# Rows through DRAM in one transfer and back by quadrant, in a kernel of pairwise bilinear terms

**Profiler page.** One profiled execution on the slowest core, in us unless ns is written; L12 is line 12 of the kernel. 1 busy time (PEld: TensorE's weight loads), 2 busy tenths in 40 slices (PEclk: granted clock), 3 DMA queues, 4 the chain that ended last, 5 costly groups with the idle time before them and its releaser, 6 DMA issues.

```text
span 1550.7 us, 16405 instructions
## 1 busy us (share of the span) xinstructions
PE 810.6 (52%) x6160; PEld 560.2 (36%) x6160; DVE 594.7 (38%) x607; ACT 207.7 (13%) x460; POOL 498.6 (32%) x516
## 2 busy tenths in 40 slices
PE   2032525356563467545663475734675456635777
PEld 2021313234342344334442353423453344424554
DVE  4143534234351245323442243512454234432454
ACT  2021302002120022001020021200220011200100
POOL 7512322344233324333323442333243323234000
PEclk9975677677785678776786687866787767866889
DMA  4434321221111211121111211112111111111110
GB/s 144 133 104 134 115 71 44 60 68 54 48 59 54 69 54 49 56 68 54 54 48 59 66 55 45 58 56 70 56 47 57 63 55 54 48 60 55 48 37 13
DMA packets 61100, 98.55 MB, mean 64 GB/s; under 512 B 11864, under 2 KB 42336, under 8 KB 60896
## 3 DMA queue, kind: packets, MB, share of 16 engines
q1 hardware_dynamic: 44640, 89.07, 17.0%
q0 software_dynamic: 16384, 8.42, 3.6%
HBM read 76.40 MB, written 21.05 MB: 63 GB/s over the span
## 4 chain that ended last, share of the span: by engine, by line
DMA 66%; PE 15%; issue 9%; DVE 6%; SPq 3%; ACT 1%; DVEq 0%; ACTq 0%
DMA s_rows<-HL 31%; DMA S<-s_rows 29%; PE t_ps L445 5%; PE z_ps L459 5%; DMA out_y<-y 4%; PE mlp_ps L479 2%; DVE prod L678 2%; SPq L287 2%; DVE HL L653 1%; DMA stage<-in_m 1%; PE hot_ps L430 1%; DVE W L648 1%; DVE picked L668 1%; ACT HL L567 1%; PE turn_ps L421 1%
## 5 line engine op out<-in xcount | busy, mean ns | idle before, releaser
L678 DVE TENSOR_TENSOR prod<-t_ps,X 128x1024 f32<-128x1024 f32 (+1 forms) x440 | 506.3, 1172 | 827.0 <-PE t_ps L445 640.8
L390 POOL DMA_INDIRECT E<-in_tbl,idx x512 | 498.4, 974 | 929.5 <-PE turn_ps L421 756.3
L445 PE MATMUL t_ps<-S,W 128*128 128x256 f32 x1680 | 361.8, 353 | 705.4 <-DMA S<-s_rows 543.2
L445 PEld LDWEIGHTS t_ps<-S,W 128*128 128x128 f32 x1680 | 284.8, 236 | 796.9 <-issue 476.6
L459 PE MATMUL z_ps<-prod,picks 128*32 128x256 f32 x3360 | 254.8, 441 | 0.0
L459 PEld LDWEIGHTS z_ps<-prod,picks 128*32 128x32 f32 x3360 | 115.5, 124 | 112.1 <-issue 61.3
L479 PE MATMUL mlp_ps<-z,stage 128*128 128x256 f32 x392 | 149.2, 490 | 2.5 <-ACT h L587 2.4
L564 ACT ACTIVATE X<-turn_ps 128x256 f32<-128x256 f32 x80 | 30.6, 383 | 721.6 <-PE turn_ps L421 677.9
L479 PEld LDWEIGHTS mlp_ps<-z,stage 128*128 128x128 f32 x392 | 85.5, 255 | 11.1 <-ACT h L587 5.6
L430 PE MATMUL hot_ps<-oh,T 128*128 128x256 f32 x256 | 51.3, 330 | 27.1 <-DVE oh L662 21.1
L653 DVE TENSOR_TENSOR HL<-X,HL 128x256 fp32r<-128x256 f32 x80 | 33.9, 425 | 64.5 <-ACT HL L567 64.4
(11 more groups left out here) (33 smaller groups left out, 130.0 us busy)
## 6 DMA issues: line engine op xcount, KB each, us to landing
S<-s_rows SPq DMA_DIRECT2D x80, 512.0 KB
s_rows<-HL SPq DMA_DIRECT2D x160, 128.0 KB
stage<-in_m SPq DMA_DIRECT2D x26, 480.0 KB, 15.1
E<-in_tbl,idx POOLq DMA_INDIRECT x512, 3.4
qp<-qp_rows SPq DMA_DIRECT2D x32, 256.0 KB, 3.4
stage<-in_w SPq DMA_DIRECT2D x1, 1792.0 KB, 8.7
z<-in_hot SPq DMA_DIRECT2D x1, 1024.0 KB, 5.3
dense<-in_dense SPq DMA_DIRECT2D x8, 128.0 KB, 3.7
```

The costliest lines, as they stand in the source:

```text
L390: pool.indirect_dma_start(out=E[:, e % E_RING, bt, s * EMB:(s + 1) * EMB], out_offset=None, in_=tables[f], in_offset=bass.IndirectOffsetOn ...
L445: last = pe.matmul(t_ps[:, (g + par) % 2, a, :], W[:, end - P:end], S[:, S_SLOT[n], a, :], start=True, stop=True)
L678: nc.vector.tensor_tensor(prod[:, g % PROD_RING, 0:size, :], t_ps[:, (g + par) % 2, 0:size, :], X[:, x_slot(m, par), :].unsqueeze(1).broad ...
```

**Timings so far.**

- time, median of 3 (lowest, highest): 1554.91 us (1550.36, 1556.45)
- profiled execution, its time and span: 1552.93 us, 1550.7 us
- busy: TensorE, VectorE, ScalarE, GpSimd: 810.6, 594.7, 207.7, 498.6 us
- TensorE mean granted clock: 0.755 of full
- SyncE's queue waiting for `s_rows<-HL` to land before the load: 601.5 us, 79 times
- TensorE waiting for `S<-s_rows`, 960 to 1145 us (one chunk): 77.4 us, 9 times
- VectorE waiting for TensorE's `t_ps`, whole span: 640.8 us
- `S<-s_rows`, `s_rows<-HL`, size of each issue: 80 x 512 KB, 160 x 128 KB
- VectorE, one-hot columns of one field at the start (two compares): 0.63 us

**Task.**

```python
def reference(dense_ctx, ids, tbl_0, ..., tbl_39, W_top1, b_top1, W_top2, b_top2, W_top3, bilinear):
    # ids (2048, 40); tables of 1,000 to 125,000 rows x 32; bilinear (780, 32, 32)
    e = jnp.stack([tbl_0[ids[:, 0]], ..., tbl_39[ids[:, 39]]], axis=1)
    iidx, jidx = jnp.triu_indices(40, k=1)
    z = jnp.einsum('bpd,pde,bpe->bp', e[:, iidx, :], bilinear, e[:, jidx, :])
    h = jnp.concatenate([z, dense_ctx], axis=1)            # 780 + 16
    h = jnp.maximum(h @ W_top1 + b_top1, 0.0)              # 512
    h = jnp.maximum(h @ W_top2 + b_top2, 0.0)              # 256
    return h @ W_top3
```

**Patch.** A block's `HL` (256 KB) is stored in one transfer over 128 partitions, 2 KB of each, where two transfers of 128 KB stood; the DRAM tensor has another order, and the load into `S` is four transfers of 32 partitions x 4 x 1 KB, where one with a doubled outer dimension stood. At the start the lookups of the first chunk go alternately to `hot_ps` and `mlp_ps`. One-hot columns of all chunks are built on VectorE with compares, where ScalarE built those of chunks 1 to 7 with Abs and Relu. Some blocks are turned one or two steps earlier, and splits at the start are reordered.

```diff
--- before.py
+++ after.py
@@ -101,7 +101,7 @@
 assert SPLIT_BY[-1] + SPLIT_AFTER[-1] == PIECES
 
 
-TURN_STEP = {4: 4, 5: 8, 6: 14, 7: 21, 8: 29, 9: 37}
+TURN_STEP = {4: 3, 5: 7, 6: 12, 7: 19, 8: 27, 9: 36}
 FIRST_TURN_STEP = {3: 2, 4: 7, 5: 12, 6: 17, 7: 23, 8: 30, 9: 38}
 NEXT_TURN_STEP = {0: 40, 1: 49, 2: 51, 3: 53}
 
@@ -174,13 +174,12 @@
         HL = sb("HL", [P, HL_RING, 2, CHUNK], F32R)
         T = sb("T", [P, len(SMALL), QT, 2, P], F32R)
         qp = sb("qp", [P, 2, 2, 2, CHUNK], F16)
-        apart = sb("apart", [P, QT, CHUNK], F16)
         oh = sb("oh", [P, OH_RING, QT, CHUNK], F32R)
         picked = sb("picked", [P, PER, CHUNK])
         prod = sb("prod", [P, PROD_RING, PER, CHUNK])
         z = sb("z", [P, ZT + Z_TWICE, CHUNK])
         stage = sb("stage", [P, ZT * HID1 + H1T * HID2])
-        cols = sb("cols", [P, H1T + 2 * H2T + 2 * QT + 1])
+        cols = sb("cols", [P, H1T + 2 * H2T + QT + 1])
         dense = sb("dense", [P, CHUNK])
         idx = [sb(f"idx{p}", [P, BT * GATHERED * PER], I32) for p in range(2)]
         ident = sb("ident", [P, P])
@@ -191,8 +190,7 @@
 
         b1, b2, w3 = cols[:, 0:H1T], cols[:, H1T:H1T + H2T], cols[:, H1T + H2T:H1T + 2 * H2T]
         first_col = H1T + 2 * H2T
-        q_of, minus_q, way_of = (cols[:, first_col:first_col + QT], cols[:, first_col + QT:first_col + 2 * QT],
-                                 cols[:, first_col + 2 * QT:])
+        q_of, way_of = cols[:, first_col:first_col + QT], cols[:, first_col + QT:]
         pick, place = picks[:, 0:2 * EMB - PER], picks[:, 2 * EMB - PER:]
         w1 = stage[:, 0:ZT * HID1].rearrange("p (t h) -> p t h", t=ZT)
         w2 = stage[:, ZT * HID1:].rearrange("p (t h) -> p t h", t=H1T)
@@ -237,7 +235,6 @@
         tails = sem("tails")
         rows_out = [sem(f"rows_out{s}") for s in range(HL_RING)]
         s_in = [sem(f"s_in{s}") for s in range(S_RING)]
-        apart_done = sem("apart_done")
         oh_built = sem("oh_built")
         oh_used = sem("oh_used")
         masked = sem("masked")
@@ -283,18 +280,18 @@
             def load_s(c, n):
                 slot, ring = S_SLOT[n], n % HL_RING
                 sp.wait_ge(tails, turn_of(c, n) + 1)
-                for part in range(2):
-                    sp.dma_start(t_rows[n, part].rearrange("d a b -> a d b"), HL[:, ring, part, :].bitcast(F32)).then_inc(rows_out[ring], FULL)
-                sp.wait_ge(rows_out[ring], (turn_of(c, n) // HL_RING + 1) * 2 * FULL)
+                sp.dma_start(t_rows[n].rearrange("a d h b -> (a d) (h b)"),
+                             HL[:, ring, :, :].rearrange("p h b -> p (h b)").bitcast(F32)).then_inc(rows_out[ring], FULL)
+                sp.wait_ge(rows_out[ring], (turn_of(c, n) // HL_RING + 1) * FULL)
                 if S_RANK[n]:
                     before = max(m for m in range(n) if S_SLOT[m] == slot)
                     sp.wait_ge(t_ready, c * NG + FIRST[before] + before + 1)
                 elif c:
                     before = max(m for m in range(BLOCKS) if S_SLOT[m] == slot)
                     sp.wait_ge(t_ready, (c - 1) * NG + FIRST[before] + before + 1)
-                sp.dma_start(S[:, slot, :, :].rearrange("p a b -> p (a b)").bitcast(F32),
-                             t_rows[n].rearrange("h d a b -> (h d) (a b)").unsqueeze(0).broadcast_to([2, P // 2, PER * CHUNK])
-                             ).then_inc(s_in[slot], FULL)
+                for quadrant in range(P // EMB):
+                    sp.dma_start(S[quadrant * EMB:(quadrant + 1) * EMB, slot, :, :].bitcast(F32),
+                                 t_rows[n, :, :, quadrant % 2].rearrange("a d b -> d a b")).then_inc(s_in[slot], FULL)
 
             def store_y(c):
                 sp.wait_ge(mlp_kept, (c + 1) * MLP_ITEMS)
@@ -421,13 +418,16 @@
                         last = pe.transpose(turn_ps[:, bt * P:(bt + 1) * P], E[:, e % E_RING, bt, :], ident[:, :])
                 last.then_inc(turned, 1)
 
-            def look_up(c, f, first=False):
+            def look_up(c, f, bank, first=False):
+                k = f // 2
                 if f % 2 == 0 and not first:
-                    pe.wait_ge(masked, mask_of(c, f // 2))
+                    pe.wait_ge(masked, mask_of(c, k))
+                elif f % 2 == 0 and k >= 2:
+                    pe.wait_ge(masked, k - 1)
                 pe.wait_ge(oh_built, look_up_of(c, f) + 1)
                 terms = [(t, part) for t in range(QT) for part in range(2)]
                 for t, part in terms:
-                    last = pe.matmul(hot_ps[:, f % 2 * CHUNK:(f % 2 + 1) * CHUNK], T[:, f, t, part, :], oh[:, f % OH_RING, t, :],
+                    last = pe.matmul(bank[:, f % 2 * CHUNK:(f % 2 + 1) * CHUNK], T[:, f, t, part, :], oh[:, f % OH_RING, t, :],
                                      start=((t, part) == terms[0]), stop=((t, part) == terms[-1]))
                 last.then_inc(oh_used, 1)
 
@@ -437,7 +437,7 @@
                     pe.wait_ge(mul_done, c * NG + g - 1)
                 if m == 0:
                     slot = S_SLOT[n]
-                    pe.wait_ge(s_in[slot], (c * S_USES[slot] + S_RANK[n] + 1) * FULL)
+                    pe.wait_ge(s_in[slot], (c * S_USES[slot] + S_RANK[n] + 1) * (P // EMB) * FULL)
                 if first:
                     pe.wait_ge(weights_split, pieces_of_tile(g, members(g)[-1]))
                 for a in members(g):
@@ -502,7 +502,7 @@
                     for ahead, n in turns_at(step, first, last):
                         turn(c + ahead, n)
                     if step in LOOK_UP_STEP and not last:
-                        look_up(c + 1, LOOK_UP_STEP[step])
+                        look_up(c + 1, LOOK_UP_STEP[step], hot_ps)
                     transform(c, step, par, first)
                     if not first:
                         for n, k in (LAST_PART if last else MLP_PART)[step]:
@@ -541,7 +541,7 @@
             pe.wait_ge(hot_split, 1)
             for b in range(HOT):
                 for f in range(b * PER, (b + 1) * PER):
-                    look_up(0, f, first=(f == 0))
+                    look_up(0, f, hot_ps if f // 2 % 2 == 0 else mlp_ps, first=True)
                 turn(0, b, first=(b == 0))
             turn(0, HOT)
             chunk(0, 0, first=True)
@@ -563,19 +563,8 @@
                 act.wait_ge(turned, turn_of(c, n) + 1)
                 nc.scalar.activation(X[:, x_slot(n, par), :], turn_ps[:, 0:CHUNK], ACT.Copy)
                 if not first:
-                    act.wait_ge(rows_out[ring], (c * (BLOCKS // HL_RING) + n // HL_RING) * 2 * FULL)
+                    act.wait_ge(rows_out[ring], (c * (BLOCKS // HL_RING) + n // HL_RING) * FULL)
                 nc.scalar.activation(HL[:, ring, 0, :], turn_ps[:, 0:CHUNK], ACT.Copy).then_inc(turn_free, 1)
-
-            def build(c, f):
-                if f % 2 == 0:
-                    act.wait_ge(qp_in[f // 2 % 2], (2 * c + f // 4 + 1) * FULL)
-                act.wait_ge(oh_used, look_up_of(c, f) - OH_RING + 1)
-                act.wait_ge(oh_built, look_up_of(c, f))
-                for t in range(QT):
-                    last = nc.scalar.activation(apart[:, t, :], qp[:, f // 2 % 2, 0, f % 2, :], ACT.Abs, bias=minus_q[:, t:t + 1])
-                last.then_inc(apart_done, 1)
-                act.wait_ge(apart_done, look_up_of(c, f) - len(SMALL) + 1)
-                nc.scalar.activation(oh[:, f % OH_RING, :, :], apart[:, :, :], ACT.Relu, bias=1.0, scale=-1.0).then_inc(oh_built, 1)
 
             def keep_z(c, par, Z):
                 act.wait_ge(summed, c * NG + (Z + 1) * ZK)
@@ -617,8 +606,6 @@
                         for n, k in (LAST_PART if last else MLP_PART)[step]:
                             if k == MLP_DEPTH[n] - 1:
                                 keep_mlp(c, n)
-                    if step in BUILD_AFTER and not last:
-                        build(c + 1, BUILD_AFTER[step])
                     if first:
                         for n in range(SPLIT_BY[step], SPLIT_BY[step] + SPLIT_AFTER[step]):
                             split_heads(n)
@@ -626,11 +613,11 @@
             act.wait_ge(hot_in, FULL)
             nc.scalar.activation(T[:, :, :, 0, :], hot_raw, ACT.Copy).then_inc(hot_heads, 1)
             split_heads(0)
-            split_heads(1)
             act.wait_ge(cols_in, FULL)
             keep_turned(0, 0, 0, first=True)
+            split_heads(1)
+            keep_turned(0, 1, 0, first=True)
             split_heads(2)
-            keep_turned(0, 1, 0, first=True)
             split_heads(3)
             keep_turned(0, HOT, 0)
             chunk(0, 0, first=True)
@@ -653,20 +640,20 @@
                 nc.vector.tensor_tensor(HL[:, n % HL_RING, 1, :], X[:, x_slot(n, par), :], HL[:, n % HL_RING, 0, :].bitcast(F32),
                                         ALU.subtract).then_inc(tails, 1)
 
-            def build_first(f):
+            def build(c, f, first=False):
                 if f % 2 == 0:
```

(26 more changed lines are left out.)

**Forecast.** The prediction took SyncE's serial queue of row stores and loads as the bound. Savings of 525 us (seven chunks), 40 (first chunk) and 20 (start), 585 together, took 1555 to 970 us, range 900 to 1090.

**After the run.** Faster: a run takes 46.1% less time than it did.

The changed kernel takes 837.03 us (median of 4, 834.72 to 840.44) against 1554.43 us; the ratio is 0.539 (95% interval 0.537 to 0.541). The predicted 970 us was 133 us too high.

A forecast was written before the change was run, and what follows sets the result against it.

The forecast's parts named there:

- a matter of shape: Row transfers on SyncE's queue: outermost dimensions 2 and 4 keep them slow; with 32 and 128, load 5 us, store 3 us.
- The fixed part of a load: Load into S: some 1.7 us independent of size, given as 12.66 us less 512 KB at 46 GB/s.
- 9 us a block: SyncE's queue: some 9 us needed for each block after the change, against the 18 us of the chain.
- The wait for S in a middle chunk goes: TensorE, middle chunk: of 77.4 us waiting for S in about 182 us, only a few us stay.
- So 105 us of work remain: TensorE, one chunk of about 182 us: 105 us of work left without the 77.4 us wait for S.
- should rise a little: TensorE's granted clock of 0.74: expected to go up slightly, with no size given.
- 525: Seven chunks other than the first: about 75 us saved in each, 525 us together.
- The first [chunk], held by weights too, about 40: First chunk: waits for weights as well as rows, so only about 40 us saved.
- The start, "about 20": Start of the kernel: about 20 us saved where a 9 us store and a 17 us load stood.
- 17 us load: Start of the kernel: a load said to stand there beside a 9 us store, in the saving of about 20 us.
- One-hot columns on VectorE do not bind: VectorE: the columns add 8 x 0.63 = 5 us to its 70 us, which does not limit the kernel.
- The strongest other way: Load: each quadrant on one or two engines, still 12.7 us plus three issues, about 1600 us; slower was given 0.03.

**Why the time fell so much further than predicted.**

The main cause of the measured 837 us is the shape of the two transfers through DRAM, above all the load's. The load's outermost dimension was 2 (a broadcast), and it kept two of the 16 DMA engines busy: share 0.12, 46 GB/s, 12.7 us. The stores' was 4: share 0.25, 84 GB/s. After the change a load alone reached 0.81 and 254 GB/s. With the two transfers of the change put into the kernel before and nothing else, it took 831.2 us against 1553.2. With the load alone spread over 64 partitions it took 943.9 us, with the stores alone spread 1376.7 us, with both 878.5 us. With the load in four transfers of 1 KB pieces that kept the outermost 2, it took 1633.7 us at a share of 0.13, so it is neither the number of transfers nor the size of the pieces. No run takes the load's outermost 2 apart from its broadcast; the stores had no broadcast, and their share went with their 4. A middle chunk fell from 181.4 to 92.4 us: of these 89 us, some 74 are TensorE's wait for `S` (76.2 us before, 2.5 after), and most of the rest is TensorE's own work, which ran faster at a higher clock once the waits were gone. That faster work and the waits of the first chunk are what the forecast left out.

The Trainium skill says in "DMA: Bandwidth & Descriptors", section "Why a DMA increments its semaphore by 16 and not by 1", that a copy runs on the largest number of engines up to 16 that divides both sides' slowest dimension. The shares 0.12 and 0.13 at 2, which are 2 of 16, and 0.25 at 4, which is 4 of 16, agree with it, as does a load with 32 at 0.81, more than 12 of 16.

- **Reading the load's and stores' share as a matter of shape, and forecasting a gain of over a third: right.** The forecast was 5 us for a load and 3 us for a store; four load issues and landing took 4.3 us (468.64 to 472.90 us in the trace after), a store 2.3 us. The fixed part of a load had been worked out as 1.7 us, but 12.66 us less 512 KB at 46 GB/s is 1.3 us; on the forecast of 5 us this has next to no effect. The queue was to need 9 us a block; where blocks followed one another it ran through one in 4.1 us, as it waits only for the store to land and not for the load. With 2.5 us of waiting for `S` in a middle chunk, the queue was not its limit.
- **The wait for S in a middle chunk goes: right.** It fell from 76.2 us to 2.5 us.
- **"So 105 us of work remain", from which it made about 107 us a chunk with a few us of waiting: wrong in size, and the first of two steps that failed.** A middle chunk took 92.4 us. The 105 us had been worked at a granted clock of 0.74, a mix of the levels 1.2 and 2.4 GHz, after waits of up to 12 us in which TensorE did nothing. With the waits gone the clock is 0.99. In a window of about one chunk TensorE was busy 85.5 us with 794 recorded matmuls where it had been 101.3 us with 770, which is 108 ns each where it was 132 ns. The prediction said "should rise a little" and booked nothing for it. That the waits held the clock down was shown by filling them with useless matmuls: clock 0.74 to 0.90, the other work 100 to 90 us a chunk, with the transfers slow as before. The Trainium skill's "TensorE: Matmul & The Clock Gate", section "HAM oscillation — how this bites in real kernels", describes a kernel whose waits for DMA put the clock back before every new tile; the trace agrees in that the mean clock was 0.74 with the waits and 0.99 without them, and that in one chunk before (480 to 662 us) it was at the lower level in nine separate stretches. Over the seven later chunks the saving was 6 x 89.0 + 66.6 = 600.6 us, where 525 had been forecast: 76 us of the miss. The last chunk saved 66.6 and not the forecast 75, as before the change it waited only 50.4 us for `S`.
- **"The first [chunk], held by weights too, about 40": wrong in size, the second step that failed.** From TensorE's first product (42.2 and 32.0 us) to the end of that chunk (298.8 and 183.0 us) 106 us were saved. The prediction took the chunk as held by the weights too and gave no row for the 40 us. TensorE waited there 119.3 us ahead of its products with no releaser named and 34.3 us for `S`; after, 20.6 and 5.1 us. Most of the waiting for weights came from the slow transfers themselves: the pieces rode on the same queue behind them and landed in 15.1 us, after the change in 5.6, and ScalarE, which splits them, waited 113.8 us for them before and 47.6 after. That TensorE's unnamed wait is the one for split weights is read from the program and from these two sums, and not shown by a run. This is 66 us of the miss.
- **The start, "about 20": 10 us**, 42.2 to 32.0 us until the first product. The "17 us load" that the prediction put there is no load of rows: the transfers of that length in the chain of the kernel before are a store queued behind a load (16.53 us, from 47.95 us) and a piece of the weights (17.25 us, from 66.06 us), and both lie in the first chunk. So where the start ends and the first chunk begins is partly a matter of counting; for the two together 60 us had been forecast, and 116 were saved. The three differences, 76 + 66 - 10 = 132 us, make up the miss of 133.
- **One-hot columns on VectorE do not bind: right.** VectorE was busy 74 us in a window of 93 us where it had been 69 of 182. They do not help either: without them, the second bank and the earlier turns the kernel took 831.2 us.
- **The strongest other way (each quadrant's transfer still on one or two engines, 1600 us) did not come**; the kernel built to have that, four loads with an outermost 2, took 1634 us, so its price was about right.

The gains of the two parts do not add up: the load alone gives 609 us, the stores alone 174 us, both 672 us. A likely reason, not tested: with the load slow, every microsecond of a store lengthens a chain that nothing hides; once the load is fast, the 6 to 8 steps by which most blocks are turned ahead of their use in that kernel hide some of it.

**What to carry to other kernels.**

Read the DMA share of a window in which one transfer runs alone: 2/16 or 4/16 points to an outermost dimension of 2 or 4, and here re-cutting two such transfers was worth the whole gain. When a wait is about to go, do not book the remaining work at the clock of the waiting kernel: take its price from a dense stretch at the full level, and add up the waits of the first chunk in its own window. A transfer that is queued behind another can still be worth a faster form: here the stores gained some 2 us each, queued or not.

**What the runs showed of the hardware that was not expected.**

- A store queued behind a load on two engines was still about 2 us quicker over 16 engines than over 4 (13.2 us against 15.3 us from its first issue to the next load's). An estimate from the bytes for each engine fits that: 256 KB over 4 engines are 64 KB each, some 3.1 us at 84 / 4 = 21 GB/s, and over 16 they are 16 KB, 0.8 us. It rests on the share and rate of the stores before; the single engines were not looked at.
- Issues on SyncE's queue are not free at this pace: 0.34 to 0.43 us for each, 1.73 us for the four of a load. Between the two kernels that have both transfers on 16 engines, with six issues a block (878.5 us) and five (831.2 us), the difference was 47 us; how much of it is the issues and how much the load's form was not separated.
- Filling waits with matmuls raised the clock from 0.74 to 0.90 and brought 0.8% of the time, as the transfers led the chain there; with the waits themselves gone, the faster work shortened every chunk.
